# Chunk 1's modulated layer behind unit 6 of chunk 0, routing of chunk 0 spread over its units, first loads in halves

**Trace summary.** The page is one execution under the profiler, slowest core; times in us unless marked ns, Lnnn a source line. Parts: engine busy times, 40 slices in busy tenths (PEclk is TensorE's granted clock), DMA queues, the critical chain, the costliest instruction groups (busy, mean ns, idle before and its releaser), DMA issues.

```text
span 365.9 us, 4649 instructions
## 1 busy us (share of the span) xinstructions
PE 349.6 (96%) x1601; PEld 279.7 (76%) x1601; DVE 216.7 (59%) x407; ACT 161.3 (44%) x277; POOL 146.8 (40%) x108
## 2 busy tenths in 40 slices
PE   7737999999999999999999999999999999999996
PEld 6525888878888788878888788887888788888884
DVE  4777797566734695556925667345955569234223
ACT  5551464524561454614545245614546145434331
POOL 1280759314551245323453145512453234532451
PEclk9996999999999999999999999999999999999999
DMA  8604304310251005310043103410051100411001
GB/s 286 277 0 146 145 2 174 115 59 0 71 189 66 23 2 173 116 57 0 11 163 116 57 0 113 148 68 17 0 174 57 57 0 10 163 58 60 0 0 57
DMA packets 9164, 29.55 MB, mean 81 GB/s; under 512 B 1216, under 2 KB 1856, under 8 KB 9152
## 3 DMA queue, kind: packets, MB, share of 16 engines
q1 hardware_dynamic: 9008, 29.23, 22.7%
q10 hardware_dynamic: 144, 0.16, 0.1%
HBM read 25.07 MB, written 4.33 MB: 80 GB/s over the span
## 4 chain that ended last, share of the span: by engine, by line
PE 92%; DVE 4%; ACT 2%; DMA 1%; issue 0%; SPq 0%; DVEq 0%; ACTq 0%
PE first_ps L241 16%; PE first_ps L242 16%; PE first_ps L246 16%; PE out_ps L246 12%; PE out_ps L242 12%; PE out_ps L241 12%; PE x_ps L246 2%; PE x_ps L241 2%; PE x_ps L242 2%; DMA x_sb<-in_x_dram 1%; PE x_ps L287 1%; ACT xs_hi L413 1%; DVE s_sel L571 0%; DVE x L525 0%; DVE above L562 0%
## 5 line engine op out<-in xcount | busy, mean ns | idle before, releaser
L713 POOL TENSOR_TENSOR hid_lo<-hid,hid_hi 128x512 fp32r<-128x512 f32 x95 | 131.2, 1385 | 198.6 <-ACT hid_hi L459 198.6
L241 PE MATMUL first_ps<-x_hi,w_hi 128*128 128x512 f32 x256 | 101.6, 397 | 1.1 <-DVE tb_all L692 1.1
L242 PE MATMUL first_ps<-x_hi,w_lo 128*128 128x512 f32 x256 | 100.7, 393 | 0.0
L246 PE MATMUL first_ps<-x_lo,w_hi 128*128 128x512 f32 x256 | 98.1, 393 | 0.0
L615 DVE TENSOR_TENSOR hid<-nonlin,comb_b 128x512 f32<-128x512 f32 x64 | 51.0, 807 | 72.4 <-ACT nonlin L451 60.3
L451 ACT ACTIVATE nonlin<-first_ps 128x512 f32<-128x512 f32 x64 | 38.4, 600 | 93.1 <-PE first_ps L246 93.1
L246 PE MATMUL out_ps<-hid_lo,w_hi 128*128 128x512 f32 x192 | 76.4, 398 | 0.0
L242 PE MATMUL out_ps<-hid_hi,w_lo 128*128 128x512 f32 x192 | 76.0, 396 | 0.0
L241 PE MATMUL out_ps<-hid_hi,w_hi 128*128 128x512 f32 x192 | 75.7, 394 | 0.0
L459 ACT ACTIVATE hid_hi<-hid 128x512 fp32r<-128x512 f32 x96 | 59.9, 624 | 7.2 <-DVE hid L615 7.2
L241 PEld LDWEIGHTS first_ps<-x_hi,w_hi 128*128 128x128 f32 x256 | 48.2, 188 | 13.8 <-issue 1.4
(11 more groups left out here) (73 smaller groups left out, 239.0 us busy)
## 6 DMA issues: line engine op xcount, KB each, us to landing
comb_b<-comb_rows SPq DMA_DIRECT2D x32, 512.0 KB, 4.0
w_sb<-in_w_dram SPq DMA_DIRECT2D x7, 512.0 KB, 8.4
x_sb<-in_x_dram SPq DMA_DIRECT2D x7, 512.0 KB, 4.8
out_dram<-out_sb SPq DMA_DIRECT2D x7, 512.0 KB, 2.6
x_sb<-in_x_dram SPq DMA_DIRECT2D x2, 256.0 KB, 4.5
comb_rows<-combT SPq DMA_DIRECT2D x32, 4.0 KB
w_sb<-in_w_dram SPq DMA_DIRECT2D x1, 256.0 KB, 3.0
out_dram<-out_sb SPq DMA_DIRECT2D x1, 256.0 KB, 2.0
```

What stands on the lines that cost most here:

```text
L241: nc.tensor.matmul(out_ap, hi_l, hi_r, start=start, stop=False)
L242: nc.tensor.matmul(out_ap, lo_l, hi_r, start=False, stop=False)
L246: return nc.tensor.matmul(out_ap, hi_l, lo_r, start=False, stop=stop)
L713: G.tensor_tensor(hid_lo[:, r, :], hid[:, r, :], f32(hid_hi[:, r, :]), ALU.subtract).then_inc(lo_done[r], 1)
```

**Timings so far.**

- median of 3 runs: 369.28 us (367.51 to 370.85)
- the profiled execution: 367.86 us
- its span: 365.9 us
- TensorE matmuls busy: 349.6 us, 96% of the span
- VectorE, ScalarE, GpSimd busy: 59%, 44%, 40%
- mean granted TensorE clock: 0.991

**Computes.**

```python
# layer 0: modulated, demodulated linear layer, with a residual; x is 16 x 256 x 256
ys = y / sqrt(256)
d = rsqrt(einsum('bi,io->bo', ys*ys, w0*w0) + 1e-8)
x = x + einsum('bsi,io->bso', x * ys[:, None, :], w0) * d[:, None, :]
# layer 1: mixture of experts, every token through the shared and all 8 experts
s = sigmoid(x @ router_w.T + (t_emb @ router_t_w.T)[:, None, :])
combine = gates of the two highest s + router_bias, from s alone, over their sum
shared = (silu(x @ sw1.T) * (x @ sw3.T)) @ sw2.T            # hidden width 512
routed = sum_e combine[:, e] * (gelu(x @ rw1[e].T) @ rw2[e].T)  # hidden width 128 each
out = x + (shared + routed) / 3
```

**Patch.** On TensorE `first_chunk` replaces the first call of `chunk`: units 1 to 6 run before `modulated(1)`, and `router(1)` comes behind unit 7. On VectorE, `logits`, `ranks` and `gates` of chunk 0 come behind units 0, 1 and 2, those of chunk 1 behind units 6, 8 and 9, and the low part of `w1` piece 1 moves here from GpSimd. On ScalarE and GpSimd the order of the splits changes. The load of x goes first on SyncE's queue; `w0` goes in two halves on ScalarE's, and `cond` ahead of the other small inputs. The high and low parts of `w0` and chunk 0's `xs` are made half by half, the demodulation sums come after the first half's matmuls, and the demodulation steps use PSUM and one more buffer.

```diff
@@ -24,7 +24,8 @@
 SU = HS // P
 U = SU + E
 RING = 4
-WARM = 19
+WARM = 18
+MOD_AT = 6
 BANKS = 4
 LAG = 3
 W1P = 4
...
@@ -134,13 +135,17 @@
         x2_ps = [psum(f"x2_ps{j}", [P, T]) for j in range(KC)]
         out_ps = [psum(f"out_ps{j}", [P, T]) for j in range(KC)]
         lg_ps = x2_ps[0]
-        demod_ps = out_ps[0][:, 0:KC * B].rearrange("p (o b) -> p o b", o=KC)
+        def beside(j):
+            return out_ps[0][:, j * KC * B:(j + 1) * KC * B].rearrange("p (o b) -> p o b", o=KC)
+
+        demod_ps, var_ps, step_ps = beside(0), beside(1), beside(2)
         tb16_ps = out_ps[1][0:B, 0:E]
         tb_ps = first_ps[BANKS - 1][:, 0:CH * E].rearrange("p (c e) -> p c e", c=CH)
 
 
-        small_in, w0_in = sem("small_in"), sem("w0_in")
...
@@ -187,10 +192,11 @@
 
         @block.sync
         def _(sp):
-            sp.dma_start(w0_sb[:], w0).then_inc(w0_in, 16)
             for c in range(KC):
                 sp.dma_start(x_sb[0][:, c], x[0, :, c]).then_inc(x_first[c], 16)
-            for j in range(W1P // 2):
+            for c in range(KC):
+                sp.dma_start(w1_sb[:, 0, c], w1[0, :, c]).then_inc(w1_first[c], 16)
+            for j in range(1, W1P // 2):
                 sp.dma_start(w1_sb[:, j], w1[j]).then_inc(w1_in[j], 16)
             sp.dma_start(w2_sb[:, 0], w2[0]).then_inc(w2_in[0], 16)
             sp.dma_start(x_sb[1][:], x[1]).then_inc(x_in[1], 16)
...
@@ -267,16 +274,18 @@
                 cols = [slice(o * P, (o + 1) * P) for o in range(KC)]
                 for c in range(KC):
                     pe.wait_ge(xs_hi_done, KC * k + c + 1)
+                    if first:
+                        pe.wait_ge(w0_lo_done, c + 1)
                     for o in range(KC):
                         high(x2_ps[o][:], w0_hi[:, c, cols[o]], w0_lo[:, c, cols[o]], xs_hi[:, c, :], c == 0)
-                    if first and c == 0:
-                        demodulation()
-                        time_bias()
                     pe.wait_ge(xs_lo_done, KC * k + c + 1)
                     for o in range(KC):
                         mm = low(x2_ps[o][:], w0_hi[:, c, cols[o]], xs_lo[:, c, :], c == KC - 1)
                         if c == KC - 1:
                             mm.then_inc(l0_done, 1)
+                    if first and c == 0:
+                        demodulation()
+                        time_bias()
 
             def router(k, par):
...
@@ -357,16 +366,29 @@
                     mm = low(out_ps[o][:], w_hi, rhs_lo, u == U - 1)
                 mm.then_inc(second_done[r] if len(blocks) == KC else last_done, 1)
 
-            def chunk(k, par, first=False, last=False):
+            def first_chunk():
+                first_layer(0, 0, 0, True)
+                router(0, 0)
+                pe.wait_ge(tb_all_done, 1)
+                for u in range(1, U):
+                    first_layer(u, 0, 0, True)
+                    if u == MOD_AT:
+                        pe.wait_ge(lgT_done, 1)
+                        modulated(1)
+                    if u >= LAG:
+                        second_layer(u - LAG, 0, True)
+                    if u == MOD_AT + 1:
+                        router(1, 1)
+
+            def chunk(k, par, last=False):
                 for u in range(U):
-                    first_layer(u, k, par, first)
+                    first_layer(u, k, par, False)
                     if u >= LAG:
-                        second_layer(u - LAG, k, first)
-                    elif not first and u < LAG - 1:
+                        second_layer(u - LAG, k, False)
+                    elif u < LAG - 1:
                         second_layer(u - LAG + U, k - 1, False)
                     if u == 1:
-                        if not first:
-                            second_layer(U - 1, k - 1, False)
+                        second_layer(U - 1, k - 1, False)
                         if not last:
 
                             modulated(k + 1)
...
@@ -380,14 +402,11 @@
 
             pe.wait_ge(zeros_done, 1)
             warm(WARM)
-            pe.wait_ge(w0_lo_done, 1)
             modulated(0, first=True)
 
             pe.wait_ge(tb_spread_done, 1)
             nc.tensor.matmul(tb_ps, parity_sb, tb_spread[:], start=True, stop=True).then_inc(tb_mm, 1)
-            router(0, 0)
-            pe.wait_ge(tb_all_done, 1)
-            chunk(0, 0, first=True)
+            first_chunk()
             with pe.Fori(0, (CH - 2) // 2) as i:
                 chunk(2 * i + 1, 1)
...
@@ -458,42 +468,69 @@
                     act.wait_ge(second_done[r], turn(u, k) - 1)
                 nc.scalar.activation(hid_hi[:, r, :], hid[:, r, :], ACT.Copy).then_inc(hi_done[r], 1)
 
-            def chunk(k, par, first=False, last=False):
-                if not first:
-                    hidden_hi(U - 1, k - 1, False)
+            def first_chunk():
+                x2_split(0, 0)
+                w1_split(1)
+                w2_split(0)
+                nonlinear(0, 0)
+                w1_split(2)
+                nonlinear(1, 0)
+                hidden_hi(0, 0, True)
+                router_score(0)
+                w1_split(3)
+                hidden_hi(1, 0, True)
+                nonlinear(2, 0)
+                nonlinear(3, 0)
+                scaled_hi(1, 1)
+                hidden_hi(2, 0, True)
+                w2_split(1)
+                hidden_hi(3, 0, True)
+                nonlinear(SU, 0)
+                for u in range(SU + 1, U):
+                    nonlinear(u, 0)
+                    if u == MOD_AT + 2:
+                        router_score(1)
+                    hidden_hi(u - 1, 0, True)
+                    if u == MOD_AT + 1:
+                        w2_split(2)
+                    if u == MOD_AT + 4:
+                        x2_split(1, 1)
+
+            def chunk(k, par, last=False):
+                hidden_hi(U - 1, k - 1, False)
                 if not last:
                     scaled_hi(k + 1, 1 - par)
                 for u in range(U):
                     nonlinear(u, k)
-                    if first:
-                        meanwhile(u)
                     if u > 0:
-                        hidden_hi(u - 1, k, first)
+                        hidden_hi(u - 1, k, False)
                     if u == SU - 1 and not last:
                         router_score(k + 1)
                     if u == SU + 2 and not last:
                         x2_split(k + 1, 1 - par)
 
-            act.dma_start(small_sb[:], small).then_inc(small_in, 16)
+            act.dma_start(small_sb[:, 0:KC * B], small[:, 0:KC * B]).then_inc(cond_in, 16)
+            for c in range(KC):
+                act.dma_start(w0_sb[:, c], w0[:, c]).then_inc(w0_in[c], 16)
+            act.dma_start(small_sb[:, KC * B:], small[:, KC * B:]).then_inc(small_in, 16)
 
             act.wait_ge(pad_done, 1)
             nc.scalar.activation(demod_tmp[:, 0, 0:1], comb_pad[:, 0, 0:1], ACT.Sqrt)
-            act.wait_ge(w0_in, 16)
-            nc.scalar.activation(w0_hi[:], w0_sb[:], ACT.Copy).then_inc(w0_hi_done, 1)
-            act.wait_ge(ys_done, 1)
-            scaled_hi(0, 0, first=True)
-            act.wait_ge(w1_in[0], 16)
...
@@ -625,23 +665,39 @@
                     V.scalar_tensor_tensor(out=out_sb[:, o, toks], in0=out_ps[o][:, toks], scalar=OUT_SCALE,
                                            in1=x2[par][:, o, toks], op0=ALU.mult, op1=ALU.add).then_inc(out_done, 1)
 
-            def chunk(k, par, first=False, last=False):
-                if not last and not first:
+            def first_chunk():
+                w1_low(1)
+                hidden(0, 0, True)
+                logits(0)
+                hidden(1, 0, True)
+                ranks(0)
+                hidden(2, 0, True)
+                gates(0, True)
+                hidden(3, 0, True)
+                scaled_lo(1, 1)
+                for u in range(SU, U):
+                    hidden(u, 0, True)
+                    if u == MOD_AT:
+                        residual(1, 1)
+                        logits(1)
+                    if u == MOD_AT + 2:
+                        ranks(1)
+                    if u == MOD_AT + 3:
...
@@ -658,41 +714,42 @@
                 op.then_inc(setup_v, 1)
                 dve.wait_ge(setup_v, steps)
 
-            def w2_low(j):
-                dve.wait_ge(w2_hi_done[j], 1)
-                V.tensor_tensor(w2_lo[:, j], w2_sb[:, j], f32(w2_hi[:, j]), ALU.subtract).then_inc(w2_lo_done[j], 1)
-
+            def w1_low(j):
+                dve.wait_ge(w1_hi_done[j], 1)
+                V.tensor_tensor(w1_lo[:, j], w1_sb[:, j], f32(w1_hi[:, j]), ALU.subtract).then_inc(w1_lo_done[j], 1)
 
             V.memset(out_sb[:, 0, 0:1], 0.0).then_inc(stored, 1)
-            dve.wait_ge(w0_in, 16)
-            V.tensor_tensor(w0_sq[:], w0_sb[:], w0_sb[:], ALU.mult).then_inc(squares_done, 1)
-            dve.wait_ge(small_in, 16)
+            dve.wait_ge(cond_in, 16)
             step(V.tensor_scalar(ys[:], cond_sb, L0_SCALE, None, ALU.mult))
```

(118 more changed lines are left out.)

**Effect.** Faster: a run takes 1.4% less time than it did.

The changed kernel takes 364.08 us (median of 4 runs, 362.47 to 366.58) against 370.06 us for the kernel before in the same session: 0.986 of its time (95% interval 0.9814 to 0.9906). The forecast was 359.6 us, with a range of 356.5 to 363.5. The change gains 6.0 us where 9.7 were forecast. Two runs of the last experiment's kernel, at 884.18 and 698.52 us, were disturbed and are left out of its figures.

The account below looks back on a forecast made before the run. TensorE was taken to bound the kernel, busy without a gap from 42 us on. The sum was 369.3 - 9.7 - 1.5 + 1.5 = 359.6 us, range 356.5 to 363.5.

Parts of the forecast that it names:

- The first term: Chunk 0 on TensorE: the 8.2 us wait for xs_lo and 1.5 us of slow matmuls go, 9.7 us together.
- The second term: Prologue: x no longer behind w0 and demodulation steps in PSUM start unit 0 earlier, 1.5 us gained.
- The third term: Chunk 0: waits for gates at second-layer unit 4 and for chunk 1's later routing, 1.5 us lost.
- a step: Chunk 0's routing on VectorE: a step beside GpSimd can again take 1.76 us.
- nothing after chunk 0 changes: All chunks after chunk 0: no change in time was expected there.

Follow-up runs that it names:

- the last experiment's kernel: New loads, half-wise splits and PSUM demodulation steps of the changed kernel alone, all engines running chunk 0 in the order before: 1.0013 of the kernel before.

**Why the forecast was off.**

The forecast was 359.6 us, a gain of 9.7 us. Measured was 364.08 us against 370.06, a gain of 6.0. The gain comes from the new order: TensorE no longer waits 8.2 us in chunk 0 for `xs_lo`, the low part of chunk 1's scaled input. What is missing was lost in chunk 0 as well, to VectorE's routing steps that were held beside GpSimd's subtracts: such a step ended only with the subtract. The forecast was made of three terms.

The first term was the wait for `xs_lo` and the slow matmuls behind it, 9.7 us. It was right: the changed kernel has neither. With chunk 0's routing freed of its holds as well, TensorE's stretch from unit 1 of chunk 0 to the start of chunk 1 fell from 45.82 to 35.77 us, so the old order lost 10.0 us there.

The second term was an earlier start by 1.5 us, from x loaded ahead of w0 and from demodulation steps in PSUM. In the first profile after, unit 1 came 1.81 us sooner, but that this lay so close was luck. With the new loads, halves and demodulation steps alone, and the old order, the kernel took 1.0013 of the time before (0.9981 to 1.0045). Later profiles of kernels with this prologue had unit 1 at 16.70 to 18.92 us, against 15.65 in the first and 17.46 before the change. One execution is not the rule. The kernel with the old order also had router 0 back ahead of unit 0, so what the new order by itself gives the start was not measured.

The third term was new waits of 1.5 us, and it failed most. By starts they cost 41.63 − 35.77 = 5.9 us ahead of chunk 1 and 0.8 us in its first unit, 6.7 us in all. The 5.9 us come from VectorE's routing steps beside GpSimd's subtracts. Five steps of chunk 0's routing that read two operands from SBUF (`lg`, `tie`, `above`, `gate_f` and `comb_s`) took 9.14 us together, and 1.39 us once one operand of each stood in PSUM. With chunk 0's routing moved in this way, the kernel took 358.28 us where the changed kernel took 363.81 on the same chip; with two of GpSimd's weight subtracts left out instead, 359.02. The forecast had seen the mechanism (one step of 1.76 us before the change) and allowed for "a step" of that kind. The new order puts GpSimd's subtracts of 1.3 to 2.6 us beside five such steps, and puts four of these ahead of hidden units that TensorE waits for and all five ahead of the gates.

The hold was in the kernel before as well. There two steps of chunk 0's routing were held: `s_sel` took 1.76 us where 0.19 is usual, and the sum of `above` and `tie` 1.49 us where 0.42 is usual:

```profile
23.29 1.26 POOL L713 TENSOR_TENSOR hid_lo<-hid,hid_hi 128x512 fp32r<-128x512 f32 x1 [1.16 <-ACT hid_hi L459]
23.34 1.49 DVE L562 TENSOR_TENSOR above<-above,tie 128x256 f32<-128x256 f32 x1
```

VectorE worked without a pause from them to `xs_lo`, so by estimate (1.49 − 0.42 and 1.76 − 0.19 us) some 2.6 of the 8.2 us were this hold. The new order took the wait away but had five steps held instead of two.

The 0.8 us in chunk 1's first unit is the wait for `x_lo`. It stayed when chunk 0's routing was freed, and the forecast's "nothing after chunk 0 changes" missed it. In VectorE's program `x_lo` comes behind the routing of chunk 1, which the change moved to the end of chunk 0; no run took that away.

The terms are read from single profiles, and the timed runs gained more than these show. Without the earlier start the two profiles give 45.82 − 41.63 − 0.79 = 3.4 us; the timed gain was 6.0 (95% interval 3.5 to 6.9). The kernel with its routing in PSUM gives 9.2 us by its profile and 11.3 by its times (9.7 to 13.1). One candidate is the granted clock. Its mean over the span was 0.991 in the profiled execution of the kernel before, but 0.971 to 0.986 in 25 of 30 runs of that kernel beside the later ones, and 0.999 or 1.000 in six of eight runs of the changed kernel. The start by the new order is another candidate; which of them it is stays open.

The Trainium skill states the rule, in "SBUF — State Buffer", section "SBUF: two separate sides": VectorE and GpSimd share a pair of ports as an exclusive lock, for which a VectorE instruction with two SBUF inputs contends with a GpSimd instruction that reads SBUF; whoever starts first has it for its whole instruction, and the other is blocked. The rows agree: the sum of `above` and `tie` took 2.51 us and ended 0.28 us behind a subtract that had started before it, and took 0.42 us with a PSUM operand.

Two doubts can be dropped. One was that the steps' place among the hidden units was to blame: with that order kept and only the operands moved, TensorE's waits in the rest of chunk 0 were gone. With the hidden units served first the kernel even took 366.97 us, as five steps were held again (8.77 us together) and the gates were made only at 37.29 us instead of 32.77. The other was that the gates' way through DRAM was too long: with the routing freed it took 6.5 us from the first store to the first use, and TensorE did not wait for it.

**What to carry to other kernels.**

When a change moves small VectorE steps to where GpSimd works, price each step that reads two SBUF operands at the rest of the GpSimd subtract beside it, not at its own duration, and count all of them. One operand in an idle PSUM bank frees such a step: here 9.14 us became 1.39. A gain at the start of a kernel that one profile shows should be weighed against several runs before it goes into a sum.

**What the hardware showed beside this.**

The first matmuls of the prologue, after a gap of 0.75 to 1.8 us behind the warming ones, ran at two paces in different executions: 0.23 us from start to start in four profiles (of before, of the changed kernel twice, and of the one with two subtracts left out), 0.43 us in the other three. In the kernel before, the matmuls behind the 8.2 us wait also start 0.43 us apart, and there the granted clock reads 0.50. In the prologue the clock row showed 1.00 at the slow pace too, so the pace had to be read from the starts. The length of the gap does not sort them: 1.77 us went with the fast pace, 0.75 us with the slow one. The slow pace was seen only with the new prologue, in three of its six profiles; the old one has a single profile. What decides the pace, and whether the change made the slow one more frequent (it has 18 warming matmuls instead of 19), was not tried.
